# A recommender tower on one core: dense part and first unit in another order, and the last unit's last product on GpSimd

### What is the reference?

```python
e = jnp.stack([tbl_t[ids[:, t]] for t in range(16)], axis=1)        # 2048 x 16 x 16
# _L0_rec_ref(e, r_x0, w, alpha, hv), xl = e:
A = jnp.repeat(x0, s, axis=1)
Bm = jnp.repeat(xl, f, axis=2).reshape(b, s * f, d)
z = jnp.einsum('bnh,bnd,nk,khd,kd->bkh', A, Bm, alpha, w, hv[..., 0])
z = z.reshape(z.shape[0], -1)
h = jnp.concatenate([z, dense_ctx], axis=1)                          # 256 + 16 columns
h = jnp.maximum(h @ W_top1 + b_top1, 0.0)                            # 512
h = jnp.maximum(h @ W_top2 + b_top2, 0.0)                            # 256
y = h @ W_top3                                                       # 2048 x 1
```

### What was edited?

Four orders of TensorE's program change. In the prologue, `dense_layer(0)`, `contract(1, 0)` and `contract(2, 0)` go ahead of `transpose_e(1)`, and that transpose has a wait less. In units 1 to 9, `dense_layer(u)` goes ahead of `contract(3, u)`, and in units of 256 rows `third_layer(u - 1)` goes ahead of `contract(4, u)`. In the last unit, `transpose_chunk(2, u)` goes ahead of the dense layer and `spread_e(u, 2)` ahead of `contract(1, u)`. Last, the fifth product of the last unit (128 x 1024 elements) leaves VectorE, where it was made in two halves out of PSUM: ScalarE copies the bank into SBUF (`e_last`), and GpSimd makes the product in one instruction after its last gather.

```diff
     if u == LAST:
-        return [("e0", u), ("b", u - 1), ("e1", u), ("a0", u), ("a1", u), ("e2", u), ("y", u - 1)]
+        return [("e0", u), ("b", u - 1), ("e1", u), ("e2", u), ("a0", u), ("a1", u), ("y", u - 1)]
...
     if u == 0:
-        return [("eT", 0), ("eT", 1), ("a0", 0), ("a1", 0)]
+        return [("eT", 0), ("a0", 0), ("a1", 0), ("eT", 1)]
...
+def third_layer_last(u):
+    return UNITS[u][2] == P
...
+            n = NPIECE * LAST + NPIECE - 1
+            s, at, wd = UNITS[LAST]
+            pool.wait_ge(x_in[2][s % 2], 16 * (s // 2 + 1))
+            pool.wait_ge(contracted, n - NPR + 1)
+            pool.wait_ge(e_last_ready, 1)
+            nc.gpsimd.tensor_tensor(piece[n % NPR][:, 0:HALF_H * wd].rearrange("p (h n) -> p h n", n=wd),
+                                    xp[2][s % 2][:].rearrange("p (h n) -> p h n", n=W)[:, :, at:at + wd],
+                                    e_last[:].rearrange("p (o n) -> p o n", o=1).to_broadcast([P, HALF_H, wd]), ALU.mult).then_inc(prod_last_ready, 1)
...
+                    if (c, s) == (2, LAST):
+                        act.wait_ge(e_full, 3 * LAST + 3)
+                        nc.scalar.activation(e_last[:], e_rep[2][:, 0:P], ACT.Copy).then_inc(e_last_ready, 1)
...
-                for c in range(3):
+                for c in range(2 if u == LAST else 3):
...
-                        parts = 2 if (u, c) == (LAST, 2) else 1
-                        rows = HALF_H // parts
...
-                if u == 1:
-
-                    pe.wait_ge(oh_kept, 4 * (NPAIR - 1) + 1)
...
-                pe.wait_ge(prod_ready, n + 1)
+                if n == NPIECE * LAST + NPIECE - 1:
+                    pe.wait_ge(prod_last_ready, 1)
+                else:
+                    pe.wait_ge(prod_ready, n + 1)
                 for half in range(2):
-                    if (u, k, half) == (LAST, NPIECE - 1, 1):
-                        pe.wait_ge(prod_ready, n + 2)
...
             spread_e(0, 2)
+            dense_layer(0)
+            contract(1, 0)
+            contract(2, 0)
             transpose_e(1)
-            contract(1, 0)
+            contract(3, 0)
             spread_e(1, 0)
-            contract(2, 0)
+            contract(4, 0)
             spread_e(1, 1)
-            contract(3, 0)
-            dense_layer(0)
-            contract(4, 0)
...
-                for k in range(4):
+                for k in range(3):
                     contract(k, u)
                 dense_layer(u)
+                contract(3, u)
+                if not third_layer_last(u):
+                    third_layer(u - 1)
                 contract(4, u)
-                third_layer(u - 1)
+                if third_layer_last(u):
+                    third_layer(u - 1)
...
             spread_e(u, 1)
+            transpose_chunk(2, u)
             dense_layer(u)
+            spread_e(u, 2)
             contract(1, u)
-            transpose_chunk(2, u)
             contract(2, u)
-            spread_e(u, 2)
             contract(3, u)
```

More of the change, by code:

```diff
@@ L142, in emptied_in @@
     a0, a1, b, y = [(name, u - 1) for name in ("a0", "a1", "b", "y")]
-    before = [("y", u - 2)] if 2 <= u <= BY_CHUNK[0] else []
+    before = [("y", u - 2)] if 2 <= u <= BY_CHUNK[0] and third_layer_last(u - 1) else []
     if u == LAST:
@@ L148, in emptied_in @@
     if u < LAST:
-        return before + [a0] + ([("eT", u)] if u > 1 else []) + [a1, b]
+        return before + [a0] + ([("eT", u)] if u > 1 else []) + [a1, b] + ([] if third_layer_last(u) else [y])
     return [a0, a1, ("b0", u - 1), ("b1", u - 1), y]
@@ L192, in interaction_tower @@
         x_t = [sb(f"x_t{u}", [P, X_BLOCKS, XB, SUB]) for u in range(2)]
+        e_last = sb("e_last", [P, P])
         z = sb("z", [P, 2, W])
@@ L256, in interaction_tower @@
         prod_ready = sem("prod_ready")
+        e_last_ready, prod_last_ready = sem("e_last_ready"), sem("prod_last_ready")
         contracted = sem("contracted")
@@ L524, in _ @@
                             dve.wait_ge(contracted, n - NPR + 1)
-                        parts = 2 if (u, c) == (LAST, 2) else 1
-                        rows = HALF_H // parts
[L528 to L531, removed]
+                        e = e_rep[c][:, l * W:l * W + wd].rearrange("p (o n) -> p o n", o=1).to_broadcast([P, HALF_H, wd])
+                        nc.vector.tensor_tensor(piece[n % NPR][:, 0:HALF_H * wd].rearrange("p (h n) -> p h n", n=wd), x, e,
+                                                ALU.mult).then_inc(prod_ready, 1)
                 if u == 0:
```

### Where does the old version spend its time?

The page is one execution under the profiler, slowest core; times in us unless marked ns, Lnnn a source line. Parts: engine busy times, 40 slices in busy tenths (PEclk is TensorE's granted clock), DMA queues, the critical chain, the costliest instruction groups (busy, mean ns, idle before and its releaser), DMA issues.

```text
span 221.2 us, 4930 instructions
## 1 busy us (share of the span) xinstructions
PE 193.1 (87%) x2082; PEld 141.6 (64%) x2082; DVE 145.8 (66%) x158; ACT 54.3 (25%) x154; POOL 155.0 (70%) x164
## 2 busy tenths in 40 slices
PE   0098989989569899997999799999999989999986
PEld 0065548844235485784586388878786969779864
DVE  3499999999998916169629909391827365563450
ACT  3200270331310131411131041414141323223214
POOL 4777777777777777777777777777777777777200
PEclk9999999999955999999999999999999999999999
DMA  6769999999987999999589978999915950100000
GB/s 168 212 183 362 375 259 259 283 202 345 352 171 139 246 331 290 192 308 314 117 200 402 191 133 317 216 180 360 217 15 179 303 113 6 12 6 10 6 0 0
DMA packets 36477, 44.12 MB, mean 199 GB/s; under 512 B 26684, under 2 KB 30024, under 8 KB 33224
## 3 DMA queue, kind: packets, MB, share of 16 engines
q1 hardware_dynamic: 30800, 41.36, 64.7%
q0 software_dynamic: 5120, 1.32, 5.8%
q10 hardware_dynamic: 536, 1.13, 1.5%
HBM read 38.52 MB, written 5.28 MB: 198 GB/s over the span
## 4 chain that ended last, share of the span: by engine, by line
POOL 57%; issue 25%; PE 11%; DVE 5%; DMA 2%; ACT 0%; DVEq 0%
POOL e_nat L351 57%; DVE prod L531 5%; PE bank L645 3%; PE bank L691 3%; PE bank L674 2%; PE bank L630 2%; DMA e_nat<-in_tbl_dram,ids 1%; PE bank L663 1%; DMA ids<-in_ids_dram 1%; PE bank L704 1%; PE bank L606 0%; DVEq L154 0%; ACT z L416 0%; ACT y L445 0%
## 5 line engine op out<-in xcount | busy, mean ns | idle before, releaser
L351 POOL DMA_INDIRECT e_nat<-in_tbl_dram,ids x160 | 154.8, 968 | 51.0 <-issue 48.5
L531 DVE TENSOR_TENSOR prod<-x_odd,bank 128x1024 f32<-128x1024 f32 (+2 forms) x31 | 45.6, 1525 | 34.5 <-issue 27.1
L531 DVE TENSOR_TENSOR prod<-x_even,bank 128x1024 f32<-128x1024 f32 (+1 forms) x30 | 45.3, 1571 | 26.0 <-issue 24.6
L645 PE MATMUL bank<-prod,c_all 128*32 128x128 f32 (+1 forms) x960 | 45.3, 321 | 6.0 <-DVE prod L531 5.8
L564 PE MATMUL bank<-late,small_parts 125*64 125x512 bf16 x216 | 35.7, 409 | 13.6 <-DVE late L507 12.5
L645 PEld LDWEIGHTS bank<-prod,c_all 128*32 128x32 f32 x960 | 25.0, 111 | 21.5 <-DVE prod L531 10.3
L507 DVE TENSOR_SCALAR late<-x_odd,const 125x2048 bf16<-125x2048 f16 x54 | 36.4, 744 | 1.8 <-DMA x_odd<-idx 1.4
L564 PEld LDWEIGHTS bank<-late,small_parts 125*64 125x64 bf16 x216 | 19.2, 116 | 25.7 <-issue 13.2
L674 PE MATMUL bank<-z,late 128*128 128x128 f32 (+1 forms) x192 | 32.7, 316 | 1.6 <-ACT z L416 1.2
L674 PEld LDWEIGHTS bank<-z,late 128*128 128x128 f32 x192 | 27.0, 191 | 6.6 <-ACT z L416 5.3
L691 PE MATMUL bank<-h,late 128*128 128x128 f32 (+1 forms) x192 | 30.6, 312 | 0.0
(11 more groups left out here) (40 smaller groups left out, 104.3 us busy)
## 6 DMA issues: line engine op xcount, KB each, us to landing
x_even<-x_by_f SPq DMA_DIRECT2D x12, 1024.0 KB, 8.8
x_odd<-x_by_f SPq DMA_DIRECT2D x12, 1024.0 KB, 9.9
x_by_f<-x_t SPq DMA_DIRECT2D x32, 160.0 KB
x_nat<-in_r_x_dram SPq DMA_DIRECT2D x8, 624.0 KB, 6.4
e_nat<-in_tbl_dram,ids POOLq DMA_INDIRECT x160, 2.3
x_odd<-idx SPq DMA_DIRECT2D x4, 512.0 KB, 7.4
prod<-in_sel_a_dram SPq DMA_DIRECT2D x1, 1280.0 KB, 11.6
x_odd<-idx ACTq DMA_DIRECT2D x2, 512.0 KB, 4.4
```

Source lines behind the costliest of these rows:

```text
L351: nc.gpsimd.indirect_dma_start(e_nat[:, g, n * D:(n + 1) * D], None, T[f"tbl_{t}"], bass.IndirectOffsetOnAxis(ap=ids[:, g, t:t + 1], axis= ...
L531: nc.vector.tensor_tensor(into[:, h:h + rows], x[:, h:h + rows], e, ALU.mult).then_inc(prod_ready, 1)
L645: ins = nc.tensor.matmul(zp[32 * q:32 * q + 32, half * W:half * W + wd], c_all[:, k, pair, :], piece[n % NPR][:, pair * wd:(pair + 1) * wd ...
```

### How fast was the old version?

| what | before |
|---|---|
| time, median of 3 | 223.7 us |
| profiled execution, its own time | 223.08 us |
| its span | 221.2 us |
| TensorE matmul busy | 193.1 us (87%) |
| VectorE busy | 145.8 us (66%) |
| ScalarE busy | 54.3 us (25%) |
| GpSimd busy | 155.0 us (70%), 160 of its 164 instructions gathers |
| L645 contractions, TensorE | 45.3 us in 960 matmuls |
| L663 dense layer, TensorE | 10.2 us in 96 matmuls |
| idle of ScalarE before L416 (copy of z), for TensorE | 51.4 us |

### What happened to the run time?

The changed kernel takes 225.75 us in the median of 22 runs (223.66 to 230.06), the kernel before 223.84 us beside it (222.81 to 228.51). In these runs the times of both kernels lie in two groups with nothing between: before 17 runs up to 224.26 (mean 223.69) and 5 from 226.81 on, after 11 runs up to 225.16 (mean 224.54) and 11 from 226.34 on. So about 0.85 us of the loss is in the lower group, and the rest comes from more runs in the upper one. The profiled execution after took 227.03 us, so its trace shows an upper run, and its 4 us over the profile before are not the typical loss.

The account below looks back on a forecast made before the run. Bounds: GpSimd, issuing a gather every 1.25 us until 205.4 us, and TensorE, working in order behind the gathers. Sum: 223.7 - 0.1 (ahead of the last unit) + 0.5 (the end) = 224.1 us, range 222.9 to 225.3 us.

Parts of the forecast that it names:

- The last product on GpSimd, forecast at 0.5 us: At the end: GpSimd's product assumed at 2.3 us, then all 16 matmuls of contraction 4, ending 0.5 us later.
- The hole ahead of unit 1 is filled in the prologue, and the lead is lost again: Prologue: fills TensorE's 4.54 us hole, unit 1 ends some 7 us earlier; TensorE then waits some 4 us at unit 3.
- low clock: TensorE, behind its wait for unit 3's gathers: the clock may halve again, losing part of the lead.
- The dense layer ahead of the fourth contraction, forecast at about 0.1 us for each small unit: Small units: dense layer ahead of contraction 3 hides a 0.5 us wait; contraction 4 waits for VectorE, about 0.1 us stays.
- At most 0.36 us gained at unit 9, and nothing lost: Unit 9: its completing gather lands at 182.7 us, TensorE already transposes it at 183.06, so at most 0.36 us is left.
- The possible loss of up to 1.5 us: Slow side of the range: a slower GpSimd product or another halved clock costs up to 1.5 us more.

### Why was the prediction right in its direction and too small?

Forecast were 224.1 us (222.9 to 225.3), with slower as the likeliest outcome. Measured was a ratio of 1.0064 (1.0041 to 1.0088), which makes 225.1 us out of 223.7: slower, inside the range, but 1.4 us of loss where 0.4 was forecast.

**Main cause.** The last product on GpSimd makes the kernel's end 1.0 us longer: from the last unit's second transpose to the end of the span it is 14.2 us after and 13.2 before. Of this, 0.40 us is z coming later, and 0.6 us is GpSimd itself, which is done only 8.26 us after the end of its last instruction and so holds up the end of the program. With the product put back on VectorE and the rest of the change kept, the stretch took 12.9 us, and the kernel was as fast as the one before (ratio 1.0003, 0.9958 to 1.0047). The other 0.4 us of the 1.4 is the balance of the reordering. Without the last step's x loads, three of 1 MB, it would have gained about 0.5 us: the kernels then stand 0.52 us apart (224.23 against 223.71 us), though the end is 1.0 us longer there too. With the loads about 0.9 us is lost again (1.4 less 0.52). They fill the DMA engines for some 10 us, and in the changed kernel they are issued earlier against unit 8's last gather (2.53 us ahead of it, before 0.93 us, in the traces), which then lands 6.1 us after its issue. TensorE stands still for 2.99 us and goes on at a granted clock of 0.54.

**The last product on GpSimd, forecast at 0.5 us.** The steps up to z were right: the product took 2.35 us (2.3 assumed, twice VectorE's 1.17), ScalarE's copy 0.28 us (0.27), and from the transpose of the second chunk to z it was 6.49 us after 6.09, so 0.40 us longer. The page "GPSIMD Engine Reference" of the Trainium skill, section "Elementwise — side-by-side cycle accounting", gives 4497 ns against VectorE's 2293 for 2048 elements; half of that, an estimate of 2.25 us, agrees with the 2.35 measured. But the sum took for granted that what stands behind z is the same in both kernels, and the term was half of the 1.0 us measured: the time from the last store's issue to the end of the span went from 1.5 to 2.1 us, as GpSimd's drain, the closing instruction that lasts until the engine is done, was now the last to end. Two parts of it the forecast did not separate: the order of the last unit gains 0.25 us (z after 5.84 us with VectorE making the product), and GpSimd's product costs 0.65 up to z.

**The hole ahead of unit 1 is filled in the prologue, and the lead is lost again.** Right in kind. The hole fell from 4.54 to 1.99 us, and at unit 3 TensorE waited for gathers, because GpSimd still issues one every 1.25 us. Three sizes were off. Unit 1 was forecast to end some 7 us earlier, and unit 2 started 3.50 us earlier (88.77 after 92.27); the clock still fell behind the shorter hole (0.7 and 0.6 of full in two slices). The wait before unit 3 was forecast at some 4 us and was 2.39 us. And no low clock was seen behind it, which I had feared.

**The dense layer ahead of the fourth contraction, forecast at about 0.1 us for each small unit.** Right: from unit 5's transposes to unit 6's it was 10.12 us (140.48 to 150.60) after 10.21 (141.51 to 151.72).

**At most 0.36 us gained at unit 9, and nothing lost.** This step failed. I took the gathers' landing as fixed at 2.3 us after issue, the median, though the same row showed a maximum of 8.1, and forecast the start of unit 9 at about 182.7 to 183.1 us. Without the last x loads that is what came: unit 9 at 183.28. With them it came at 186.02 in the profiled run. A kernel that runs ahead also issues its loads ahead, and I didn't ask what those would meet. The possible loss of up to 1.5 us was in the text, but put down to the clock and to GpSimd.

**What is shown, and what is not.** That the x loads make the holes is shown by moving them: held until unit 8's gathers had landed, they took that hole away and made one of 3.50 us before unit 9, and the kernel took 228.0 us; left out, both kernels stayed below 225.3 us in 24 runs. That GpSimd's product lengthens the end is the same in all eight traces: 2.1 to 2.2 us from the last store to the end of the span in the five kernels that have it, 1.5 in the three that don't. The division of the 1.4 us (1.0 for the end, 0.9 for the loads, 0.5 given back) is rough, as the interval of the 1.4 alone reaches from 0.9 to 2.0 us. That the change makes the meeting more frequent is not shown: it rests on counts (11 of 22 runs above 226 us, before 5 of 22) and on one trace each for the issue times, and with all of the reordering kept and the last product back on VectorE only 3 of 12 runs were above 226 us, much the share of the kernel before beside it (7 of 30). Single traces differ, too: without the loads the kernel before came to unit 9 at 184.13 us, and with them at 183.06. Which part of the reordering does it is not settled: undoing the prologue gave 1.0037 (0.9996 to 1.0078), which fits either answer; in the traces the loads move with the order in the middle units (166.73 us with the old order there, 164.91 to 165.84 with the new one).

### What carries over to other kernels?

Where one engine issues many small transfers at a fixed pace and another queue now and then sends megabytes, the worst landing of the small ones, not their median, can decide what a faster program is worth (6.1 us against 2.3 here): before you move work forward, look at which loads go forward with it and what goes out beside them. A load that is needed much later (here 30 us) should not be issued just ahead of the last small transfer of a unit, and delaying it blindly can move the collision to the next one, as it did here (228.0 us). Handing one last product to an idle GpSimd pays only if it may take twice VectorE's time plus the copy out of PSUM; here VectorE came free 1.63 us before GpSimd was done. And follow the change to the end of the program, not only to the next tile: an engine that takes long to be done (8.26 us for GpSimd here) must have its last instruction early. Here only 7.66 us of other work stood behind it (216.74 to 224.40).

### What did the runs show that I had not expected?

- A wait of TensorE for gathers does not always lower its clock: behind 2.39 us before unit 3 no slice of the strip falls below 9, behind 2.99 us before unit 8 it was granted 0.54 and 0.61 in the next two windows of 2 us, and behind 1.99 us before unit 1 two slices show 0.7 and 0.6.
- A gather of 128 rows lands 2.3 us after its issue in the median, but up to 6.1 and 8.3 us beside three loads of 1 MB.
- GpSimd's closing drain ends 8.24 us after the end of its last gather (three traces) and 8.26 us after the end of its product (five traces).
- Beside the changed kernel's runs, the times of the kernel before fell into two groups some 2.5 us apart (up to 224.26, from 226.81). In 30 later runs of it some lay between (225.32, 225.62, 225.92). Above 225.2 us nothing was seen in 24 runs without the last three loads.
